# The row maximum of attention split into three bfloat16 parts on VectorE, turned and subtracted in bfloat16

### Which function is being tuned?

```python
def _mha(q, k, v):                       # q (32,128,512), k = v = ctx
    scores = einsum('bhqd,bhkd->bhqk', qh, kh) / sqrt(32)
    scores = where(causal, scores, -10000.0)
    attn = softmax(scores, axis=-1)
    return einsum('bhqk,bhkd->bhqd', attn, vh)
...
x = x + _mha(_layernorm(x), ctx, ctx)
x = x + ffn(_layernorm(x), w_gate, w_up, w_down)   # silu(gate) * up, then down; _q_act and _q_w round
```

### What was edited?

VectorE now writes the maximum as three parts, each in the upper 16 bits of a 32-bit place, which is a bfloat16 number: the upper half of the negated minimum, the upper half of what is left after adding it back, and the rest. That takes four more small reductions a tile, three of which each need the one before. PE turns only the upper halves, now a bfloat16 transpose, ACT copies them as bfloat16, and `picks` is a bfloat16 matrix with the signs of the parts, so that the 16 products of `subtract_maxima` are bfloat16 and sum the parts. `pick` is built by three operations at the start.

```diff
...
 W_TURN1 = 10
 W_TURN2 = 11
 HALVES = 3
+DIAGONALS = 20
 SPARE = 6
 CONSTS = 15
 MASKS = 2
...
         minusb = sb("minusb", [P, P], BF16)
         future_s, future_t, masked_t = (
             hT[:, TILES - SPARE - 3 + i, :].rearrange("p (j c) -> p j c", j=HG) for i in range(3))
-        pick = sb("pick", [P, GROUPS], F32)
-        picks = sb("picks", [P, GROUPS, P], F32)
+        places = sb("places", [P, DIAGONALS], F32)
+        pick = sb("pick", [P, 2, GROUPS], F32)
+        picks = sb("picks", [P, GROUPS, P], BF16)
         tops = sb("tops", [P, HG, GROUPS, 2], F32)
         minus_half = sb("minus_half", [P, 2], F32)
         zeros = hT[:, 0, :]
...
         kT = sb("kT", [P, 2, GROUPS, P], F32)
         pT = sb("pT", [P, HALVES, 2, GROUPS, P], F32)
         nmax = sb("nmax", [P, 2, HG, HD], F32)
-        nT = sb("nT", [P, P], F32)
+        nT = sb("nT", [P, P], BF16)
         rsum = sb("rsum", [P, 2, HO], F32)
         attn = sb("attn", [P, D], F32)
         h = sb("h", [P, 2, D], F32)
...
         s_done = sem("s_done")
         max_ready = sem("max_ready")
         nmax_ready = sem("nmax_ready")
+        split_steps = sem("split_steps")
         st_done = sem("st_done")
         exp_done = sem("exp_done")
         pv_done = sem("pv_done")
...
             def turn_maxima(n):
                 pe.wait_ge(nmax_ready, n + 1)
                 pe.wait_ge(k_copied, min(n + 2, TILES))
-                nc.tensor.transpose(turn[:, 0:P], nmax[:, n % 2, :, :].rearrange("p r c -> p (r c)"),
-                                    ident[:, :]).then_inc(n_turned, 1)
+                upper = nmax[:, n % 2, :, :].rearrange("p r c -> p (r c)").bitcast(BF16)
+                nc.tensor.transpose(turn[:, 0:P // 2].bitcast(BF16),
+                                    upper.rearrange("p (c t) -> p c t", t=2)[:, :, 1],
+                                    identb[:, :]).then_inc(n_turned, 1)
 
             def mask_turned(n):
                 for eye, mask in ((minusb, future_t), (hundredb, masked_t)):
...
                                  ).then_inc(identb_ready, 1)
             nc.scalar.activation(minusb[:, :], ident[:, :], ACT.Copy, scale=-1.0
                                  ).then_inc(identb_ready, 1)
-            act.wait_ge(pick_ready, 1)
-            nc.scalar.activation(picks[:, :, :], pick[:, :].unsqueeze(2).to_broadcast([P, GROUPS, P]),
+            act.wait_ge(pick_ready, 3)
+            nc.scalar.activation(picks[:, :, :], pick[:, 1, :].unsqueeze(2).to_broadcast([P, GROUPS, P]),
                                  ACT.Copy).then_inc(picks_ready, 1)
 
             def scale_mask(n):
...
             def copy_maxima(n):
                 act.wait_ge(n_turned, n + 1)
                 wait(act, st_done, n)
-                nc.scalar.activation(nT[:, :], turn[:, 0:P], ACT.Copy).then_inc(n_copied, 1)
+                nc.scalar.activation(nT[:, :], turn[:, 0:P // 2].bitcast(BF16), ACT.Copy).then_inc(n_copied, 1)
 
             def exponentials(n):
                 act.wait_ge(st_done, n + 1)
...
             nc.vector.memset(amax[:, :, :], 0.0).then_inc(edge_ready, 1)
             nc.vector.memset(zb[:, :, BLOCK, 0:NB], 0.0).then_inc(edge_ready, 1)
             dve.wait_ge(ident_in, 16)
-            nc.vector.tensor_reduce(pick[:, :],
-                                    ident[:, :].rearrange("p (r c) -> p c r", c=HD)[:, 0:GROUPS, :],
+            nc.vector.tensor_reduce(places[:, :],
+                                    ident[:, :].rearrange("p (r c) -> p c r", c=HD)[:, 0:DIAGONALS, :],
                                     AX, ALU.add).then_inc(pick_ready, 1)
+            dve.wait_ge(pick_ready, 1)
+            diagonal = places[:, :].rearrange("p (s g) -> p s g", g=GROUPS)
+            nc.vector.tensor_tensor(pick[:, 0, :], diagonal[:, 4, :], diagonal[:, 1, :], ALU.subtract
+                                    ).then_inc(pick_ready, 1)
+            dve.wait_ge(pick_ready, 2)
+            nc.vector.tensor_tensor(pick[:, 1, :], pick[:, 0, :], diagonal[:, 3, :], ALU.subtract
+                                    ).then_inc(pick_ready, 1)
 
             def statistics(n):
                 dve.wait_ge(x_in[n % AHEAD], (n // AHEAD + 1) * 16)
...
                 wait(dve, n_turned, n - 1)
                 dve.wait_ge(max_ready, n * 2 + 2)
                 nc.vector.tensor_reduce(nmax[:, u, :, 0:GROUPS], tops[:, :, :, :], AX, ALU.min
+                                        ).then_inc(split_steps, 1)
+                nc.vector.tensor_reduce(upper_half(u, 1), tops[:, :, :, :], AX, ALU.min, negate=True
+                                        ).then_inc(split_steps, 1)
+
+            def upper_half(u, s):
+
+                half = nmax[:, u, :, s * GROUPS:(s + 1) * GROUPS].bitcast(BF16)
+                return half.rearrange("p r (g t) -> p r g t", t=2)[:, :, :, 1]
+
+            def pairs(u, s):
+
+                both = nmax[:, u, :, s * GROUPS:(s + 2) * GROUPS]
+                return both.rearrange("p r (t g) -> p r g t", t=2)
+
+            def split_maxima(n):
+                u = n % 2
+                dve.wait_ge(split_steps, n * 4 + 2)
+                nc.vector.tensor_reduce(nmax[:, u, :, 2 * GROUPS:3 * GROUPS], pairs(u, 0), AX, ALU.add
+                                        ).then_inc(split_steps, 1)
+                dve.wait_ge(split_steps, n * 4 + 3)
+                rest = nmax[:, u, :, 2 * GROUPS:3 * GROUPS].unsqueeze(3)
+                nc.vector.tensor_reduce(upper_half(u, 3), rest, AX, ALU.min, negate=True
+                                        ).then_inc(split_steps, 1)
+                dve.wait_ge(split_steps, n * 4 + 4)
+                nc.vector.tensor_reduce(nmax[:, u, :, 4 * GROUPS:5 * GROUPS], pairs(u, 2), AX, ALU.add
                                         ).then_inc(nmax_ready, 1)
 
             def reciprocals(n):
...
                                         ).then_inc(y_free, 1)
 
             steps([(OUT, reciprocals), (OUT, weigh_outputs), (SHIFT2, shifts2), (SCORE, maxima),
-                   (SCORE, limit_maxima), (W_MAXIMA, weight_maxima), (W_FACTORS, weight_factors),
+                   (SCORE, limit_maxima), (SCORE, split_maxima), (W_MAXIMA, weight_maxima), (W_FACTORS, weight_factors),
                    (W_POWERS, element_powers), (W_POWERS, weight_magic), (TURN_H, scale_hidden),
                    (OUT, statistics2),
                    (STATS, statistics), (OUT, mean_and_variance2), (STATS, mean_and_variance),
```

### Where does the old version spend its time?

One profiled execution on the slowest core, in us unless ns is written; L12 is line 12 of the kernel. 1 busy time (PEld: TensorE's weight loads), 2 busy tenths in 40 slices (PEclk: granted clock), 3 DMA queues, 4 the chain that ended last, 5 costly groups with the idle time before them and its releaser, 6 DMA issues.

```text
span 713.4 us, 23043 instructions
## 1 busy us (share of the span) xinstructions
PE 691.3 (97%) x8824; PEld 472.3 (66%) x8869; DVE 610.1 (86%) x1428; ACT 531.5 (75%) x919; POOL 436.9 (61%) x451
## 2 busy tenths in 40 slices
PE   8999999999999999999999999999999999999997
PEld 4788888888888888898554555555545545544443
DVE  5588989998899999988689989889888798888886
ACT  4545577767677776777598888888888788777776
POOL 5677888888798888878545445444354344344342
PEclk9999999999999999999999999999999999999999
DMA  6332133323123322220000000000000000000001
GB/s 196 106 104 74 68 105 105 95 89 106 62 76 106 107 91 76 76 62 3 1 2 31 31 29 17 31 16 31 16 31 15 30 31 16 31 15 32 28 18 46
DMA packets 20990, 39.31 MB, mean 55 GB/s; under 512 B 2320, under 2 KB 2448, under 8 KB 20880
## 3 DMA queue, kind: packets, MB, share of 16 engines
q1 hardware_dynamic: 20880, 37.82, 15.7%
HBM read 29.43 MB, written 8.39 MB: 53 GB/s over the span
## 4 chain that ended last, share of the span: by engine, by line
PE 60%; POOL 19%; DVE 10%; issue 8%; ACT 2%; DMA 0%; POOLq 0%; SPq 0%; DVEq 0%; ACTq 0%
PE s_ps L574 30%; PE o_ps L600 15%; POOL wy L851 5%; POOL wy L840 5%; DVE tops L910 5%; PE turn L586 4%; PE o_ps L532 4%; POOL x L822 2%; POOL hT L859 2%; POOL wM L859 2%; DVE hT L1034 2%; PE s_ps L443 1%; PE s_ps L517 1%; POOL rstd L817 1%; PE s_ps L483 1%
## 5 line engine op out<-in xcount | busy, mean ns | idle before, releaser
L866 POOL TENSOR_TENSOR qT<-pT,ctx 128x512 fp8e4<-128x512 f32 x128 | 152.3, 1190 | 200.2 <-DVE ctx L1107 200.2
L732 ACT ACTIVATE qT<-qT 128x512 bf16<-128x512 fp8e4 x128 | 146.1, 1141 | 14.6 <-DVE kT L1100 13.6
L574 PE MATMUL s_ps<-gateT,hT 128*128 128x512 bf16 x494 | 129.3, 381 | 1.6 <-issue 0.5
L574 PE MATMUL s_ps<-upT,hT 128*128 128x512 bf16 x499 | 130.1, 380 | 0.7
L600 PE MATMUL o_ps<-downT,kT 128*128 128x512 bf16 x500 | 129.3, 379 | 0.9 <-issue 0.2
L532 PE MATMUL o_ps<-vals,pT 128*128 128x33 f32 x1024 | 124.5, 277 | 4.3 <-issue 4.2
L532 PEld LDWEIGHTS o_ps<-vals,pT 128*128 128x128 f32 x1024 | 119.5, 192 | 11.0 <-issue 7.2
L1072 DVE TENSOR_TENSOR pT<-pT,s_ps 128x512 f32<-128x512 f32 x128 | 87.7, 685 | 43.5 <-ACT pT L719 38.8
L739 ACT ACTIVATE kT<-turn 128x512 bf16<-128x512 bf16 x128 | 76.2, 596 | 44.5 <-PE turn L586 44.2
L1078 DVE TENSOR_REDUCE ctx<-pT 128x16 f32<-128x512 f32 x128 | 87.8, 686 | 4.4
L574 PEld LDWEIGHTS s_ps<-upT,hT 128*128 128x128 bf16 x512 | 50.3, 98 | 61.1 <-issue 1.1
(11 more groups left out here) (104 smaller groups left out, 1230.0 us busy)
## 6 DMA issues: line engine op xcount, KB each, us to landing
x<-x_dram SPq DMA_DIRECT2D x32, 256.0 KB, 2.6
ctx<-ctx_dram SPq DMA_DIRECT2D x32, 256.0 KB, 2.9
out_dram<-pT SPq DMA_DIRECT2D x32, 256.0 KB, 2.0
wraw<-w_gate_dram SPq DMA_DIRECT2D x16, 256.0 KB, 3.6
wraw<-w_up_dram SPq DMA_DIRECT2D x16, 256.0 KB, 3.9
wraw<-w_down_dram SPq DMA_DIRECT2D x16, 256.0 KB, 4.2
ident<-identity_dram SPq DMA_DIRECT2D x1, 64.0 KB, 1.8
```

Of the source, the lines that this page charges most:

```text
L574: mm = nc.tensor.matmul(to[:, s, :], hT[:, tile, k * P:(k + 1) * P], w[:, k, cols], start=(k == 0), stop=(k == NK - 1))
L732: nc.scalar.activation(blocks_last(fzb[:, s, :]), fz8[:, c % 3, :].rearrange("p (b j) -> p j b", b=NB), ACT.Copy).then_inc(fzb_ready, 1)
L866: nc.gpsimd.tensor_tensor(fz8[:, c % 3, :].rearrange("p (b j) -> p b j", b=NB), inter[:, s, :].rearrange("p (b j) -> p b j", b=NB), finv[: ...
```

### How fast was the old version?

| | |
|---|---|
| median of 3 runs | 714.97 us (712.72 to 718.73) |
| the profiled execution: its time, its span | 715.2 us, 713.4 us |
| busy in the span | PE 691.3, DVE 610.1, ACT 531.5, POOL 436.9 us |
| busy in the stretch 240 to 300 us, inside the attention steps | PE 58.0, DVE 55.5, ACT 44.4, POOL 50.4 of 60 us |
| busy in the stretch 370 to 700 us, feed-forward | PE 328.0, DVE 284.5, ACT 274.9, POOL 146.6 of 330 us |
| granted clock of TensorE, mean | 0.995 |
| chain that ended last, by engine | PE 60%, POOL 19%, DVE 10%, issue 8%, ACT 2% |

### What was predicted before the run?

DVE's order of work, with GpSimd, was taken to bound the attention steps; reductions of 1.66 us a pair, less waits of 0.4 and 0.2, left about 1.0 us, 16 us over 16 pairs: 731 us, range 722 to 741.

### What happened to the run time?

Slower: a run takes 1.2% more time than it did.

The split kernel took 721.99 us in the median of 4 runs (718.98 to 727.59), the kernel before 714.08 us beside it (712.72 to 718.73). The ratio is 1.0116, with a 95% interval of 1.0079 to 1.0153: 8 us slower, half of the 16 us that were forecast, and just under the range. The profiled execution took 718.98 us, with a span of 717.2 us.

What follows compares the result with a forecast made beforehand.

Steps and rivals of the forecast that it cites:

- 16 us that were forecast: Attention steps: about 1.0 us a pair of tiles left after DVE's waits, over 16 pairs.
- PE's saving: Attention steps: subtraction from 1.17 to 0.41 us, 0.76 us a tile, 24 us over 32 tiles, expected to become waiting.
- That VectorE, with GpSimd, sets the step and the fullest engine PE fits into it: Attention steps: DVE's order of work, with GpSimd, sets the 20.31 us pair of tiles; PE fits into it.
- VectorE's cost of 0.83 us a tile: DVE, attention steps: four small reductions, 0.11 + 3 x 0.24 us a tile, 1.66 us a pair, 26.6 us in all.
- all other waits: DVE, attention steps: a faster PE may shorten waits other than the weights' transfer by an estimated 0.2 us a pair.
- VectorE's wait for the weights' transfer: DVE, attention steps: 6.1 us of waiting in about 14 pairs, 0.4 us a pair, can take up added work.
- The other side: Attention steps: PE is the limit, DVE's 4.5 idle us absorb the reductions, 700 us; faster by over 1% given 0.07.

### Why the prediction had the way right and the size wrong

The main cause of the measured 8 us (ratio 1.0116) is the work added to VectorE. The kernel before with only the four reductions added to VectorE, and nothing taken from PE, took 6.3 us more (1.0088, interval 1.0064 to 1.0112) at a granted clock of 0.995 to 0.997. The rest most likely went to TensorE's clock; that part's size is open. The two halves do not add up: PE's saving alone cost 1.51%, the reductions alone 0.88%, both together 1.16%.

**That VectorE, with GpSimd, sets the step and the fullest engine PE fits into it: right in the main.** With PE's saving alone, and no work added to VectorE, the kernel did not get faster but slower, 724.6 us against 712.6 (1.0151). In its stretches at full clock PE was busy 53.6 of 60 us instead of 58, and VectorE did 112 operations in a stretch that had held 110. PE's products then wait for VectorE's last read of their bank and go on 0.1 us after it. But the step is not VectorE's order alone: in both kinds of step a way from the maximum over PE and ScalarE (ACT) to the factors of the hidden rows ends at nearly the same time (below), and there VectorE had room.

**PE's saving: right in the products, wrong in what became of it.** The prediction took 0.76 us a tile from the subtraction and expected PE to wait instead. The subtraction did fall from 1.17 to 0.40 us. But PE's busy time went down by 7.1 us, not 24, since it now had stretches at 1.2 instead of 2.4 GHz: 47.8 us of the first 360, against 6.8 before. In one of them 32 records of products took 2.06 us instead of 1.11. That this costs time was shown on the kernel with PE's saving alone: with 32 idle products a tile put back it went from 1.0151 to 1.0033 times the kernel before, while the clock rose from between 0.955 and 0.969 to between 0.974 and 0.990. The prediction had no term for it. The split kernel with the same filling had 1.0073 instead of 1.0116, with overlapping intervals. In two pairs of tiles of the split kernel, each with a stretch at the low clock, the pair took 20.6 us, as with the reductions alone at full clock: a PE with waits can take up part of a slow stretch. The Trainium skill, "TensorE: Matmul & The Clock Gate", in Part 1, on the clock gate, says that a gate passes half or all of the clock, depending on how busy PE has lately been; these runs agree, with a granted clock of 0.50 in one stretch of the split kernel and 1.00 ahead of it, and with 1.2% less time from added work.

**VectorE's cost of 0.83 us a tile: right in itself, 0.74 us as an interval on the timeline; wrong in what of it stays.** This is the step that failed. The prediction let 0.6 of 1.66 us a pair of tiles be taken up and kept 1.0 us, 16 us in all. With the reductions alone the pair grew from 20.31 to 20.60 us: 0.3 us, not 1.0. The room was in both steps of the pair.

- In the step with the two passes over the weights' powers, VectorE goes from the maximum to its scaling of the hidden rows in 2.62 us before, and 2.66 us with the reductions (medians of tiles 12 to 29). The prediction did not see this room. Before, the second pass took 1283 to 1291 ns in 10 of 16 pairs, because GpSimd's rounding ran at the same time; with the reductions ahead of it, it took 560 ns. The first pass grew by about 0.23 us (median 1062 to 1292 ns). The Trainium skill, "SBUF — State Buffer", section "Who interferes with whom", says that GpSimd and a VectorE operation in certain fast modes need one pair of ports, and the later one waits for the whole instruction. The trace agrees roughly: GpSimd's rounding, begun inside the first pass, took 1.76 us instead of 1.04 and was over at 211.21 us, and the second pass, begun at 210.34 us, ended 0.42 us later, not the full 0.56 us.
- In the other step it goes from 2.95 to 3.17 us. Before, VectorE waited there for the weights' transfer, in the stretch from 60 to 360 us 6.1 us in all; with the reductions 1.1 us. The prediction had counted this one. It had put all other waits at an estimated 0.2 us a pair; that for the factors, in both kinds of step, went from 5.7 to 2.7 us, which is 0.2 us a pair.

The shortened pass is no free gain. When the collision was removed from the kernel before, by moving the rounding on GpSimd, the pass fell to 560 ns and the time stayed (1.0015, interval 0.9984 to 1.0046): VectorE then waits 0.86 us for factors that PE turns and ACT copies, 2.58 us after the maximum. They set a floor of 2.62 us there, and in the kernel before the collision filled the time up to it. The reductions filled it in its place. Where they stood behind the passes instead, the same four cost 1.79% instead of 0.88%; the clock was a little lower too, 0.985 to 0.990, and no trace shows whether the pass was long again there.

**The range**, 722 to 741 us, leaned on VectorE's wait for the weights' transfer, with 0.2 us a pair for other waits, and allowed no elastic time inside the durations of the operations on an engine that was busy 55.5 of 60 us. The measured 721.99 us is just below it.

**The other side**, that PE is the true limit and the 24 us taken from it come back at least in part, fell with the kernel that had PE's saving alone: it took 12 us more, not less.

### What carries over to other kernels?

The durations of a nearly full engine can contain waits for another engine: before pricing added work by its interval, compare the greatest and the least duration of its neighbours in one group, and look for the chain through other engines that it must wait for anyway. Taking work from TensorE, where another engine sets the step, need not be neutral: it makes gaps, and with more gaps the clock of what is left can fall, as it did here in some stretches and not in others. A gap before a matmul for which the chain of waits names no engine (it says issue) should be held against the semaphores that the code waits for there.

### What did the hardware show unexpectedly?

Less work on TensorE made the kernel slower, 724.6 us against 712.6, and idle products of zeros brought it back to within 0.3% of the kernel before. One VectorE operation of one shape took 560 or 1290 ns, and nothing between, depending on whether GpSimd's rounding ran beside it; that rounding took 1040 to 1070 or 1760 to 1770 ns in the same way.
